# Transposed attention scores and their row maxima on 64-row tiles of TensorE, with the causal mask in two halves, and 12-column values

## The chip, the cores and the metric

One NeuronCore of a Trainium2 chip runs the whole program. The metric is the device time of one execution in microseconds (us); lower is better. The kernel before takes 1025.08 us as the median of three runs (1024.88 to 1026.16).

## The reference

The input is x of shape 4 x 512 x 128 in float32, four independent batches. Two layers follow each other, each of them a residual sum of an attention and a feed-forward part on the layer-normalised input:

```python
xn = layernorm(x)
x = x + L0_attn(xn) + L0_ffn(xn)      # 16 heads of 8, rope, causal softmax; gated silu
xn = layernorm(x)
x = x + L1_attn(xn) + L1_ffn(xn)      # hierarchical attention, 16 heads of 64;
                                      # L1_ffn: causal attention, 16 heads of 4, rope,
                                      # then 8 experts, top 2 of them
```

What matters here are the two plain causal attentions, that of `L0_attn` (head width 8) and that inside `L1_ffn` (head width 4):

```python
scores = einsum('bhqd,bhkd->bhqk', q, k) * SCALE      # masked where key > query
attn = softmax(scores)
out = einsum('bhqk,bhkd->bhqd', attn, v)
```

## The kernel before

**Operands.** `q` and `k` are split into bfloat16 parts (high, middle, low) and stacked along the contraction, so that one bfloat16 product gives scores of float32 quality. The stack of a head takes up to 50 rows. Two heads lie above each other in the 128 partitions, head `r = 0` in rows 0 to 63 and head `r = 1` in rows 64 to 127 (`SLOT = 64`). In `ks` both heads of a pair are filled. In `qs` each head has a column block of its own (`C * r + c`), whose other 64 rows were set to zero in the setup; a product over all 128 rows so yields the scores of head `r` alone. Rows 48 and 49 of a slot hold the negated row maximum of the query in `qs` (two bfloat16 parts, `m_hi` and `m_lo`) against ones in `ks`, so that the transposed scores come out with their maximum already taken off.

**An attention** has G = 4 groups `g` of four heads. For each group there are 16 row maxima (`SOFT`): `scores_q` multiplies one block of 128 queries with the `(t + 1) * 128` keys up to it, adds the mask by a second product of the identity `ident_b` with `hidden[:, 0]` on the last 128 columns, and VectorE reduces the result to one column of `maxima` (`row_maxima`, L1189). When a group's 16 are there they are transposed on TensorE (`turn_maxima`, L1453), negated on VectorE and sent into `qs` by DMA.

**A step** (32 of them in an attention, 8 a group, `i // 2` is the key block `kb`) makes the transposed scores of one head pair and one block of 128 keys: `scores_k` issues two products (L1463), one for each head, of `512 - 128 * kb` columns, and two mask products (L1466) of 128 columns with `hidden[:, 1]`. ScalarE takes both heads' scores in one exponential (L855), a block of up to 1024 columns, from one of two places of two banks. `weigh` (L1478) multiplies the exponentials with the values `v_aug`, 32 columns for each head (head width, ones for the sum, and padding), each head into its own 32 output partitions. The weighings of two steps are issued together every second step, three steps late (`LAG`), as eight products.

**Order.** Of the 64 maxima of an attention the first 32 (`AHEAD`) are made before the steps, the other 32 beside steps 0 to 15, two a step (`maximum_beside`, `places_beside`): in an even step one before and one behind `scores_k`, in an odd step one between `scores_k` and the weighings and one behind these. They alternate between two PSUM banks, so a maximum's product waits for the reduction of the one before the last. `TURN = (0, 3, 1, 2)` is the order of the widths: 128, 512, 256, 384 keys. In steps 16 to 31 only `scores_k`, the weighings and one transpose of a group's output (L1487, four products of float32, step 5 of the next group) are left; in the second attention of a batch these steps also carry the ending of the hierarchical attention (`ENDINGS`): per group four blocks `spread` of four transposes (L1508) and two blocks `hout` of 16 products (L1517). All engines work in the order in which their instructions are written down; a wait on TensorE holds up all that stands behind it there.

**Setup.** Gpsimd fills the constant tiles with memsets and two `affine_select`s, VectorE casts `ident_b`, and every engine waits for all of it (`SETUP_POOL`, `SETUP_DVE`).

## Time and profile before

| | |
|---|---|
| median of three runs | 1025.08 us |
| the profiled execution: its time, its span | 1026.91 us, 1025.0 us |
| mean granted TensorE clock | 0.975 |
| busy: TensorE products, weight loads | 911.8 us (89%), 561.6 us (55%) |
| busy: VectorE, ScalarE, Gpsimd | 550.9 us (54%), 486.9 us (48%), 92.3 us (9%) |
| scores of the maxima L1444, their masks L1447 | 131.3 us, 108.9 us busy |
| transposed scores L1463, their masks L1466 | 105.4 us, 69.8 us busy |
| weighings L1478 | 95.2 us busy |
| reductions L1189 on VectorE | 229.8 us busy, waited 110.3 us for L1447 |
| exponentials L855 on ScalarE | 174.3 us busy, waited 166.1 us for L1466 |

Busy time of TensorE is modelled to the end of each product, so that the products of a stream overlap in it; how long one holds the engine is read from the starts of its followers. The time lies 1.9 us above the span, which runs from the first to the last instruction. The granted clock is 1.0 (2.4 GHz) or 0.5 (1.2 GHz) at any moment. The engines' names in the rows are PE (TensorE's products), PEld (its weight loads), DVE (VectorE), ACT (ScalarE), POOL (Gpsimd) and SP (the DMA queue of SyncE).

### The profile page before, as it was taken

To read this page: it belongs to the slowest core of one execution; us is meant where nothing else is said; L and a number is where in the kernel's file an instruction comes from. 1 tells how busy PE (TensorE), PEld (TensorE's weight loads), DVE (VectorE), ACT (ScalarE), POOL (GpSimd) and SP (SyncE) were. 2 spreads that over 40 slices of the span, in tenths; PEclk is the share of its full clock that TensorE was granted. 3 is DMA by queue.
4 is the path that set the end of the run, shared out by engine and by line. 5 is a ranking of instruction groups with operands and counts; after the bars stand their busy time and mean duration, and the time that the engine had idled before them with its cause. 6 is when DMAs were issued, how large, how long until landed. Compare 5 with 4: busy or idle time off the path is not lost.

```text
span 1025.0 us, 22897 instructions
## 1 busy us (share of the span) xinstructions
PE 911.8 (89%) x9381; PEld 561.6 (55%) x9496; DVE 550.9 (54%) x1517; ACT 486.9 (48%) x906; POOL 92.3 (9%) x167
## 2 busy tenths in 40 slices
PE   4488799899989999999999989999998989989797
PEld 2145366565554656656554656656454556656554
DVE  5472335665684535673686434664667253565243
ACT  1145277553236377643426457654414547655221
POOL 4000310000000211000000210100000031000000
PEclk9699699999999999999999999999999999999799
DMA  8300010001300020000400020000310011000000
GB/s 282 111 2 18 11 33 2 3 2 19 46 2 1 2 70 2 3 2 3 63 1 2 1 51 21 3 2 2 45 19 3 2 35 26 2 3 2 1 0 11
DMA packets 22743, 23.30 MB, mean 23 GB/s; under 512 B 5232, under 2 KB 21488, under 8 KB 22128
## 3 DMA queue, kind: packets, MB, share of 16 engines
q1 hardware_dynamic: 20192, 19.40, 8.2%
q10 hardware_dynamic: 2448, 2.43, 0.8%
q8 instruction: 75, 1.23, 0.5%
q14 instruction: 28, 0.23, 0.1%
HBM read 9.24 MB, written 1.05 MB: 10 GB/s over the span
## 4 chain that ended last, share of the span: by engine, by line
PE 72%; DVE 12%; ACT 8%; issue 4%; DMA 1%; ACTq 1%; POOL 1%; SPq 0%; DVEq 0%; POOLq 0%
PE psum L1568 10%; PE psum L1478 8%; PE psum L1714 6%; PE psum L1444 6%; DVE maxima L1189 5%; PE psum L1463 5%; PE psum L1774 4%; PE psum L1581 4%; PE psum L1720 4%; PE psum L1740 3%; PE psum L1517 3%; PE psum L1447 2%; PE psum L1466 2%; DVE wide L1287 2%; PE psum L1487 2%
## 5 line engine op out<-in xcount | busy, mean ns | idle before, releaser
L1189 DVE TENSOR_REDUCE maxima<-psum 128x1 f32<-128x128 f32 (+3 forms) x512 | 229.8, 484 | 111.5 <-PE psum L1447 110.3
L855 ACT ACTIVATE probs<-psum 128x1024 f32<-128x1024 f32 (+3 forms) x256 | 174.3, 705 | 166.1 <-PE psum L1466 166.1
L1444 PE MATMUL psum<-ks,qs 128*128 128x128 bf16 (+3 forms) x469 | 131.3, 301 | 26.6 <-DMA ks<-parts 11.2
L1568 PE MATMUL psum<-hT,w_w 128*128 128x512 f32 x256 | 125.4, 614 | 3.8 <-DVE wide L1287 3.4
L1447 PE MATMUL psum<-hidden,ident_b 128*128 128x128 bf16 x512 | 108.9, 221 | 8.4 <-DVE maxima L1189 6.5
L1463 PE MATMUL psum<-qs,ks 128*128 128x256 bf16 (+3 forms) x488 | 105.4, 297 | 9.7 <-DVE maxima L1189 3.6
L1444 PEld LDWEIGHTS psum<-ks,qs 128*128 128x128 bf16 x512 | 49.5, 98 | 111.0 <-DVE maxima L1189 73.2
L1478 PE MATMUL psum<-probs,v_aug 128*32 128x512 f32 (+3 forms) x1024 | 95.2, 444 | 0.0
L1011 ACT ACTIVATE a_bd<-sT 32x256 f32<-32x256 f32 x192 | 78.7, 410 | 2.5
L1581 PEld LDWEIGHTS psum<-w_w,wide 128*128 128x128 f32 x512 | 64.2, 192 | 23.7 <-issue 19.0
L1581 PE MATMUL psum<-w_w,wide 128*128 128x128 f32 x512 | 69.4, 279 | 3.5 <-issue 3.5
L1714 PE MATMUL psum<-xn1T,w_qkv 128*128 128x512 f32 x128 | 68.5, 643 | 3.9 <-DVE x L1103 3.9
L1466 PE MATMUL psum<-hidden,ident_b 128*128 128x128 bf16 x512 | 69.8, 220 | 0.2 <-issue 0.2
L1568 PEld LDWEIGHTS psum<-hT,w_w 128*128 128x128 f32 x256 | 44.5, 194 | 45.1 <-issue 32.8
L1466 PEld LDWEIGHTS psum<-hidden,ident_b 128*128 128x128 bf16 x512 | 47.6, 98 | 25.5 <-issue 1.1
L1447 PEld LDWEIGHTS psum<-hidden,ident_b 128*128 128x128 bf16 x512 | 50.8, 99 | 18.3 <-issue 13.9
L1774 PE MATMUL psum<-a_bd,v_h 128*64 128x128 f32 (+3 forms) x1024 | 58.6, 256 | 0.0
L1774 PEld LDWEIGHTS psum<-a_bd,v_h 128*64 128x64 f32 x1024 | 49.5, 137 | 12.5 <-issue 7.0
L1463 PEld LDWEIGHTS psum<-qs,ks 128*128 128x128 bf16 x512 | 40.3, 99 | 28.2 <-ACT probs L855 15.0
L885 ACT ACTIVATE xn<-psum 128x512 f32<-128x512 f32 x32 | 19.1, 598 | 71.8 <-PE psum L1568 71.8
L1368 DVE TENSOR_TENSOR s<-psum,w_band 128x256 f32<-128x256 f32 x48 | 20.2, 421 | 58.2 <-PE psum L1740 58.2
L1714 PE MATMUL psum<-coarse,w_qkv 128*128 128x256 f32 x128 | 43.2, 420 | 9.1 <-ACT kT L979 3.4
(148 smaller groups left out, 1208.1 us busy)
## 6 DMA issues: line engine op xcount, KB each, us to landing
w_w<-in_w SPq DMA_DIRECT2D x3, 1024.0 KB, 8.5
qs<-parts SPq DMA_DIRECT2D x48, 64.0 KB
ks<-parts SPq DMA_DIRECT2D x36, 64.0 KB
w_qkv<-in_qkv SPq DMA_DIRECT2D x1, 1536.0 KB, 6.9
qs<-parts SPq DMA_DIRECT2D x48, 32.0 KB
ks<-parts SPq DMA_DIRECT2D x48, 32.0 KB
x_sb<-in_x SPq DMA_DIRECT2D x4, 256.0 KB, 3.0
qs<-m_hi SPq DMA_DIRECT2D x64, 2.0 KB
```

What stands on the lines that cost most here:

```text
L855: act.activation(probs[:, n % P_RING, :, 0:width], psum[:, k:k + R, 0:width], ACT.Exp, scale=(1.0 / HD0, 1.0 / HD1 ** 0.5)[a])\
L1011: ins = act.activation(a_bd[rows, u % 2, :, rows], sT[rows, u % 2, :, :], ACT.Exp, scale=HDH ** -0.5)
L1189: dve.tensor_reduce(maxima[:, g % 2, at:at + 1], s, AX.X, ALU.max)\
L1444: pe.matmul(psum[:, k, 0:(t + 1) * P], qs[:, C * r + c, t * P:(t + 1) * P], ks[:, c, 0:(t + 1) * P], start=True, stop=True)
L1447: pe.matmul(psum[:, k, t * P:(t + 1) * P], ident_b[:, :], hidden[:, 0, :], start=False, stop=True, skip_group_check=True).then_inc(*ends(b ...
L1463: pe.matmul(psum[:, k + r, 0:N - kb * P], ks[:, c, kb * P:(kb + 1) * P], qs[:, C * r + c, kb * P:N], start=True, stop=True)
L1466: ins = pe.matmul(psum[:, k + r, 0:P], ident_b[:, :], hidden[:, 1, :], start=False, stop=True, skip_group_check=True)
L1478: ins = pe.matmul(psum[32 * j:32 * j + 32, k, kb * P:N], v_aug[:, kb, g * GH + j, :], probs[:, n % P_RING, r, 0:N - kb * P], start=(kb == ...
L1568: ins = pe.matmul(psum[:, k + i, :], w[("w1", "w3")[i]][:, e, fc * P:(fc + 1) * P], hT[:, :], start=True, stop=True)
L1581: ins = pe.matmul(psum[:, k, t * P:(t + 1) * P], wide[:, 2 * (e % 2) + fc, t * P:(t + 1) * P], w["w2"][:, e * FC1 + fc, :], start=(t == 0 ...
L1714: pe.matmul(psum[:, k, 0:n], lhs, rhs, start=True, stop=True).then_inc(*ends(b, *key))
L1774: ins = pe.matmul(to, v, rhs, start=(t == 0), stop=(level == LEVELS), skip_group_check=True)
```

## The change

Four edits:

- `scores_k` uses only the 64 rows of head `r` for its product, weights and moving operand alike. The mask becomes two products for each head, also on 64 rows: `ident_h[rows, half, :]` is an identity of 64 rows at columns `64 * half`, so half 0 masks keys 0 to 63 in the first 64 queries of the block and half 1 masks keys 64 to 127 in all 128. The order is: both heads' scores, both heads' half 0, both heads' half 1.
- `scores_q` does the same for the 32 maxima made beside the steps: one product on 64 rows and two half masks of 128 and 64 columns, all for one head. The 32 ahead of the steps keep 128 rows and one mask of 128 columns.
- The maxima now alternate between the heads, `r = i % 2`, with the widths of head 0 in the order 0, 3, 1, 2 and of head 1 in the order 3, 0, 2, 1 (`place_of`). In a cycle of four steps the widths beside a step are 128 and 512, 512 and 128, 256 and 384, 384 and 256. The columns of `maxima` hold what they held.
- `v_aug` is 12 columns wide in place of 32, and a weighing writes 12 partitions of its 32.

In the setup on Gpsimd the memsets of `v_aug` and `hidden` are smaller, two more are added, and five `affine_select`s, each waiting for the one before, take the place of two; VectorE makes four more casts, for `ident_h`.

```diff
+import itertools
 from contextlib import ExitStack
...
 MT_AT = 6
-TURN = (0, 3, 1, 2)
+TURN = ((0, 3, 1, 2), (3, 0, 2, 1))
+def place_of(i):
+    r, k = i % R, i // R
+    return r, k // T, TURN[r][k % T]
 LAG = 3
...
-        hidden = sb("hidden", [P, 2, P], BF16)
+        hidden = sb("hidden", [P, P], BF16)
+        ident_h = sb("ident_h", [P, 2, P], BF16)
+        hidden_h = sb("hidden_h", [P, 2, 2, P], BF16)
...
         probs = sb("probs", [P, P_RING, R, N])
-        v_aug = sb("v_aug", [P, T, H, 32])
+        v_aug = sb("v_aug", [P, T, H, 12])
         o_sb = sb("o_sb", [P, N])
...
             pool.memset(coarse[:, :, 2 * P - BLOCK:2 * P], 0.0).then_inc(setup_pool[0], 1)
-            pool.memset(hidden[:, :, :], 0.0).then_inc(setup_pool[0], 1)
-            pool.wait_ge(setup_pool[0], 5)
-            for k, sign in enumerate((-1, 1)):
-                pool.affine_select(out=hidden[:, k, :], in_=hidden[:, k, :], compare_op=ALU.is_ge, fill=NEG,
-                                   base=0, pattern=[[sign, P]], channel_multiplier=-sign)\
+            pool.memset(hidden[:, :], 0.0).then_inc(setup_pool[0], 1)
+            pool.memset(hidden_h[:, :, :, :], 0.0).then_inc(setup_pool[0], 1)
+            pool.memset(ident_h[:, :, :], 0.0).then_inc(setup_pool[0], 1)
+            pool.wait_ge(setup_pool[0], 7)
+            pool.affine_select(out=hidden[:, :], in_=hidden[:, :], compare_op=ALU.is_ge, fill=NEG,
+                               base=0, pattern=[[-1, P]], channel_multiplier=1).then_inc(setup_pool[0], 1)
+            for k, (r, (by, sign)) in enumerate(itertools.product(range(R), enumerate((-1, 1)))):
+                to = hidden_h[SLOT * r:SLOT * r + SLOT, by, :, :]
+                pool.wait_ge(setup_pool[0], 8 + k)
+                pool.affine_select(out=to, in_=to, compare_op=ALU.is_ge, fill=NEG, base=0,
+                                   pattern=[[-sign * SLOT, 2], [sign, P]], channel_multiplier=-sign)\
                     .then_inc(setup_pool[0], 1)
...
             dve.tensor_copy(ident_b[:, :], w["ident"][:, :]).then_inc(setup_dve[0], 1)
+            dve.wait_ge(setup_pool[0], 7)
+            for r, half in itertools.product(range(R), range(2)):
+                rows = slice(SLOT * r, SLOT * r + SLOT)
+                dve.tensor_copy(ident_h[rows, half, SLOT * half:SLOT * half + SLOT], w["ident"][rows, rows])\
+                    .then_inc(setup_dve[0], 1)
             for name in ("gate", "up", "down"):
...
-                t = TURN[i % T]
-                width, at = (t + 1) * P, i // T * T + t
+                r, cc, t = place_of(i)
+                width, at = (t + 1) * P, (r * (GH // R) + cc) * T + t
                 s = psum[:, bank(b, "smax", a, g, i), 0:width]
...
-            def scores_q(b, a, g, i):
-                r, cc, t = i // (SOFT // R), i // T % (GH // R), TURN[i % T]
+            def scores_q(b, a, g, i, beside):
+                r, cc, t = place_of(i)
                 c = g * GH // R + cc
                 k = product(b, "smax", a, g, i)
-                pe.matmul(psum[:, k, 0:(t + 1) * P], qs[:, C * r + c, t * P:(t + 1) * P],
-                          ks[:, c, 0:(t + 1) * P], start=True, stop=True)
-                pe.matmul(psum[:, k, t * P:(t + 1) * P], ident_b[:, :], hidden[:, 0, :], start=False, stop=True,
-                          skip_group_check=True).then_inc(*ends(b, "smax", a, g, i))
+                rows = slice(SLOT * r, SLOT * r + SLOT) if beside else slice(0, P)
+                pe.matmul(psum[:, k, 0:(t + 1) * P], qs[rows, C * r + c, t * P:(t + 1) * P],
+                          ks[rows, c, 0:(t + 1) * P], start=True, stop=True)
+                if not beside:
+                    pe.matmul(psum[:, k, t * P:(t + 1) * P], ident_b[:, :], hidden[:, :], start=False, stop=True,
+                              skip_group_check=True).then_inc(*ends(b, "smax", a, g, i))
+                    return
+                for half in range(2):
+                    n = t * P + SLOT * half
+                    ins = pe.matmul(psum[:, k, n:(t + 1) * P], ident_h[rows, half, :],
+                                    hidden_h[rows, 0, half, SLOT * half:P], start=False, stop=(half == 1),
+                                    skip_group_check=True)
+                ins.then_inc(*ends(b, "smax", a, g, i))
...
                 for r in range(R):
-                    pe.matmul(psum[:, k + r, 0:N - kb * P], ks[:, c, kb * P:(kb + 1) * P],
-                              qs[:, C * r + c, kb * P:N], start=True, stop=True)
-                for r in range(R):
-                    ins = pe.matmul(psum[:, k + r, 0:P], ident_b[:, :], hidden[:, 1, :], start=False, stop=True,
-                                    skip_group_check=True)
+                    rows = slice(SLOT * r, SLOT * r + SLOT)
+                    pe.matmul(psum[:, k + r, 0:N - kb * P], ks[rows, c, kb * P:(kb + 1) * P],
+                              qs[rows, C * r + c, kb * P:N], start=True, stop=True)
+                for half in range(2):
+                    n = SLOT * (half + 1)
+                    for r in range(R):
+                        rows = slice(SLOT * r, SLOT * r + SLOT)
+                        ins = pe.matmul(psum[:, k + r, 0:n], ident_h[rows, half, :], hidden_h[rows, 1, half, 0:n],
+                                        start=False, stop=(half == 1), skip_group_check=True)
                 ins.then_inc(*ends(b, "st", a, g, i))
...
                     j = R * cc + r
-                    ins = pe.matmul(psum[32 * j:32 * j + 32, k, kb * P:N], v_aug[:, kb, g * GH + j, :],
+                    ins = pe.matmul(psum[32 * j:32 * j + 12, k, kb * P:N], v_aug[:, kb, g * GH + j, :],
                                     probs[:, n % P_RING, r, 0:N - kb * P], start=(kb == 0), stop=(kb == T - 1),
...
                     pe.wait_ge(*nth(stack_in[a], b, 16 * STACK_DMAS[a]))
-                scores_q(b, a, g, i)
+                scores_q(b, a, g, i, n >= AHEAD[a])
                 if g and i == MT_AT:
...
 ROUTE_STEPS = 2 * T + 12
-SETUP_DVE = 3 + 4
-SETUP_POOL = 7
+SETUP_DVE = 3 + 4 + 4
+SETUP_POOL = 12
```

## Rows read from the trace of the kernel before

**Rows 1.** Busy time by stage: start:end, length, each engine, then the granted clock.

```profile
63.20:73.90 10.70, 9.85 (x100) 5.07 (x97) 7.68 (x18) 5.97 (x9) 0.00 (x0) 1.00 0.01 3
...
228.10:240.20 12.10, 12.10 (x115) 8.78 (x114) 3.17 (x6) 5.76 (x9) 0.66 (x1) 1.00 0.01 2
```

**Rows 2.** Reductions of the row maxima, a group for each width.

```profile
L1189 DVE TENSOR_REDUCE maxima<-psum 128x1 f32<-128x512 f32 x128 | 88.1, 688 | 23.4 <-PE psum L1447 23.1
L1189 DVE TENSOR_REDUCE maxima<-psum 128x1 f32<-128x384 f32 x128 | 70.7, 553 | 32.0 <-PE psum L1447 31.6
L1189 DVE TENSOR_REDUCE maxima<-psum 128x1 f32<-128x256 f32 x128 | 52.6, 411 | 2.0 <-PE psum L1447 1.8
L1189 DVE TENSOR_REDUCE maxima<-psum 128x1 f32<-128x128 f32 x128 | 36.3, 284 | 54.2 <-PE psum L1447 53.8
```

**Rows 3.** Timeline, first batch, steps with maxima beside (start, length, engine, line).

```profile
62.21 1.07 PE L1478 MATMUL psum<-probs,v_aug 128*32 128x512 f32 x8
...
63.20 0.10 PEld L1444 LDWEIGHTS psum<-ks,qs 128*128 128x128 bf16 x1 [0.84 <-DVE maxima L1189]
...
65.91 0.34 PE L1444 MATMUL psum<-ks,qs 128*128 128x384 bf16 x1
...
66.08 0.22 PE L1447 MATMUL psum<-hidden,ident_b 128*128 128x128 bf16 x1
...
66.34 0.76 DVE L1189 TENSOR_REDUCE maxima<-psum 128x1 f32<-128x384 f32 x2 [0.58 <-PE psum L1447]
...
66.95 0.10 PEld L1444 LDWEIGHTS psum<-ks,qs 128*128 128x128 bf16 x1 [0.49 <-DVE maxima L1189]
...
67.44 1.02 DVE L1189 TENSOR_REDUCE maxima<-psum 128x1 f32<-128x512 f32 x2 [0.34 <-PE psum L1447]
...
67.72 0.64 PE L1478 MATMUL psum<-probs,v_aug 128*32 128x256 f32 x8
...
68.29 0.10 PEld L1444 LDWEIGHTS psum<-ks,qs 128*128 128x128 bf16 x1 [0.41 <-DVE maxima L1189]
```

**Rows 4.** Timeline, first batch, steps without maxima.

```profile
80.15 1.94 ACT L855 ACTIVATE probs<-psum 128x1024 f32<-128x1024 f32 x2 [1.41 <-PE psum L1466]
...
86.86 0.11 PEld L1463 LDWEIGHTS psum<-qs,ks 128*128 128x128 bf16 x2 [0.41 <-ACT probs L855]
...
87.61 1.94 ACT L855 ACTIVATE probs<-psum 128x1024 f32<-128x1024 f32 x2 [0.78 <-PE psum L1466]
...
91.69 0.60 ACT L855 ACTIVATE probs<-psum 128x512 f32<-128x512 f32 x1 [0.24 <-PE psum L1466]
...
93.64 0.66 ACT L855 ACTIVATE probs<-psum 128x256 f32<-128x256 f32 x2 [0.86 <-PE psum L1466]
```

**Rows 5.** Timeline, TensorE alone, around products on 64 rows.

```profile
243.31 1.02 PE L1595 MATMUL psum<-xnT,w_qk 128*128 128x512 f32 x2
...
243.75 0.59 PE L1595 MATMUL psum<-xnT,w_qk 128*128 128x512 f32 x1
...
244.27 1.16 PE L1622 MATMUL psum<-w_up,aoT 64*128 64x128 f32 x8
...
245.35 0.70 PE L1595 MATMUL psum<-xnT,w_qk 128*128 128x512 f32 x1
```

**Rows 6.** Timeline, second attention: transposes of the hierarchical ending between two steps.

```profile
228.43 0.61 PE L1508 MATMUL psum<-w_ident,rot 128*128 128x128 f32 x4
```

**Rows 7.** Groups by form: products on tiles of 64 rows by 32 columns.

```profile
L1740 PE MATMUL psum<-kT,qT 64*32 64x32 f32 x1536 | 19.0, 199 | 3.7 <-ACT kT L979 3.6
```

**Rows 8.** Groups by form: weight loads of 32 and of 16 columns.

```profile
L1478 PEld LDWEIGHTS psum<-probs,v_aug 128*32 128x32 f32 x1024 | 21.0, 108 | 16.9 <-issue 7.5 <-ACT probs L855 2.1
...
L1453 PEld LDWEIGHTS psum<-w_ident,maxima 128*16 128x16 f32 x32 | 2.9, 89 | 1.9 <-issue 1.6
```

**Rows 9.** Timeline of the setup, and the first 128-column score group.

```profile
8.30 0.55 POOL L722 TENSOR_SCALAR_AFFINE_SELECT hidden<-hidden 128x128 bf16<-128x128 bf16 x2 [0.24 <-POOL hidden L719]
...
L1444 PE MATMUL psum<-ks,qs 128*128 128x128 bf16 x128 | 28.9, 226 | 16.8 <-DMA ks<-parts 11.2 <-DVE maxima L1189 4.8
```

## The prediction

> **What bounds the kernel now.** I read the stages first, then the groups by form, then the timeline of one step pair in each stage; busy shares alone mislead here. Both attentions of a batch have three stages: the maxima ahead (unchanged by this edit but for their order), 16 steps with maxima beside, 16 steps without.
>
> Beside the maxima, eight steps take 10.70 us, in which TensorE is busy 9.85, VectorE 7.68 and ScalarE 5.97 [rows 1]. Nobody is full; what bounds is a ring. The timeline shows it [rows 3]: a product of 384 keys starts at 65.91, its mask at 66.08, its reduction at 66.34 (0.43 after the product); the next product for that bank starts 66.95, which is the reduction's 0.553 [rows 2] and 0.06 more, and its own reduction starts at 67.44. Two reductions last 0.76, not 0.553 + 0.284, so they hide about 0.07 of each other. From 66.95 to 68.29 TensorE is the bound: maximum, scores, maximum, weighing. So each pair of steps is about 1.05 us paced by VectorE's latency plus a stretch paced by TensorE's columns. With the costs worked out below that stretch is 0.27 + 0.22 + 0.165 + 0.10 + 0.57 = 1.33 for the pair just read (1.34 measured), and 1.65, 1.43 and 1.97 for the others, the last with a transpose of maxima on top, 0.1. 4 x 1.05 + 6.48 = 10.68, against the 10.70 measured.
>
> Without maxima in the first attention, a group takes 7.46 us (80.15 to 87.61) [rows 4]. ScalarE is full only over the 512 and 384 blocks (1.94 for two of the former); before the 256, 128 and next 512 blocks it waits 0.24, 0.86 and 0.78 for the masks, so there TensorE is the bound. In the second attention these groups take 12.10 us and TensorE is busy in all of it [rows 1].
>
> **The change, part by part.** A bfloat16 product holds TensorE for its columns at 2.4 GHz: 384 columns took 0.17 [rows 3]. Let w be a step's 512, 384, 256 or 128 columns.
>
> *Scores of a step.* Before: 2w + 256 columns, 0.54, 0.44, 0.33, 0.22 us. After, if the two heads run side by side: w + 64 + 128 columns, 0.30, 0.25, 0.20, 0.14. That is 0.24, 0.19, 0.13, 0.08 less, twice a group: 1.28 us. Do tiles run side by side? Column tiles do: eight weighings of 512 float32 columns take 0.99 (62.21 to 63.20; 256 columns 0.57, so 128 and 384 near 0.35 and 0.78) [rows 3], 0.12 each, where one full product of that length takes 0.44 [rows 5]. Row tiles are only mixed with them in the hierarchical scores, 12 ns each of busy time where one lasts 199 [rows 7], which does not separate the two. I take side by side; the lower bound of the gain is none at all, and then the step costs 2w + 384 columns, 0.05 more than before.
>
> *A maximum beside.* Before w + 128 columns, after w + 192, all in one head: 0.14, 0.20, 0.25, 0.30 in place of 0.11, 0.165, 0.22, 0.27. About 0.03 more for each of 16 a group, on the ring at both ends.
>
> *Changes of tile shape.* This speaks against the change. Between two 512-column float32 products and a 64-row product 0.96 passes where the two take 2 x 0.44 [rows 5], so about 0.09 is lost, and the next 128-row product shows 0.70 where 0.59 is usual, 0.11 for a float32 load that no longer hides. The Trainium skill, "TensorEngine Tiling (Array Packing)", Key Properties, says that changing the mode drains the engine; the row agrees in kind, and by the rule alone no size follows. From 64-row scores to weighings the count of changes stays (128-row to 32-column before). New are those around full-array products: I take 0.09 into bfloat16 products and 0.14 into transposes. Bounds: nothing, if they are hidden by waits, and 0.2 each.
>
> *Sixteen steps beside.* I walk the ring with these: a product waits for the reduction of the one before the last + 0.06; its reduction starts 0.22 after its last column; reductions follow each other at 0.62, 0.48, 0.34, 0.21. With the new widths, head 1's products fall in the order 512, 128, 384, 256. In the steps of 512 and 384 columns the intervals between them are 1.35 (TensorE: 0.30 + 0.30 + 0.30 + 0.10 + weighing of 128 columns 0.35), 0.98 (VectorE), 1.84 (TensorE: 0.25 + 0.25 + 0.25 + 0.10 + 0.99) and 0.98 (both): 5.15. In those of 256 and 128: 0.88, 1.69, 0.70, 1.31: 4.58. Together 9.73 against 10.70, so -0.97. New shape changes: one around the transpose of maxima, 0.1, and two around the output transposes in half of the groups or more, 0.23. I take -0.70 a group, 16 groups: -11.2. Bounds -1.0 and -0.3, thus -16 to -5.
>
> *Sixteen steps without, first attention.* TensorE's part of the ring loses 0.19 + 0.26 + 0.16 + 0.24 = 0.85, but ScalarE becomes the bound at the 256 block, where its wait was only 0.24; following it on, the next first exponential comes 0.72 earlier, and 0.63 after one change of shape. The second group ends without a successor and saves about 0.5. I take -1.05 an attention, four of them: -4.2. Bounds -1.5 and -0.4.
>
> *Sixteen steps without, second attention.* All 1.28 is on the path. But the transposes stand between steps (one block at 228.43 [rows 6]) and the output products behind weighings; eight changes a group are new, six at 0.09 and two at 0.14: 0.82. Net -0.46, eight groups: -3.7. Bounds -8 and +1. The sums of the ending, once an attention in step 2, add 0.2 each: +0.8.
>
> *Twelve columns.* A 32-column float32 load takes 108 ns, a 16-column one 89 [rows 8]. Eight loads stand before the eight products and overlap them; at most 0.02 of each of 128 is seen: I take -0.5, between 0 and -2.5.
>
> *Setup.* Two selects took 0.55 [rows 9]; three more, on twice the elements, and waits between them are some 1.5 us, four small casts about 0.5, less what the smaller fill of `v_aug` gives back. VectorE, which sets out on the first batch behind both, is late by 0.5. What hides it is the 11.2 us wait for the stacks' DMAs before the first scores [rows 9], where transfers of the weights keep the queues full; that start also moves if they do not. I take +0.3, between 0 and +1.
>
> *The 32 maxima ahead* keep columns and products; three banks in the first attention keep VectorE fed in the new order too. Nothing, within 0.5 a batch.
>
> Sum: -11.2 - 4.2 - 3.7 + 0.8 - 0.5 + 0.3 = -18.5. From the profiled execution's 1026.9 that is 1008.4; it lies 1.8 above the median, so 1006.6 for the median: I say 1006.5.
>
> **Rivals.**
> *No side by side (slower).* If two 64-row products on different halves take turns, each step costs 0.05 more, 256 steps 13.7; maxima +0.03 for 256 is +7; new changes of shape, 0.2 x 16 + 0.82 x 8 + 0.8 + 0.7, +11. A quarter hides in waits: +24, 1049. It decides from the point where less than a third of the second head is overlapped. For it: no row shows row tiles alone. Against: column tiles and the mixed ones do overlap. Chance 0.10.
> *Shape changes dearer.* At 0.2 and more each, also between the short products and the weighings, the gain in the second attention is gone and half of that beside: -7, 1018. Chance 0.17, and 0.05 that it comes to nothing, 1024 to 1027.
> *Shape changes hidden.* If they fall into waits and maxima of the two heads overlap at step ends, -18.5 - 11 = -29: 996. Chance 0.13.
> *The clock falls.* With fewer columns streamed, TensorE might be granted 1.2 GHz in the first attention's last steps: eight groups, some 2.5 us each, +20 on the forecast, 1026. Against it: the clock is 1.00 in all stages of [rows 1], one of which has waits in half of its pairs. Chance 0.04.
>
> **How the numbers follow.** The forecast has 0.51 (its own range 998 to 1014). The range runs from the hidden rival's 994 to 1025, beyond the dear one's; left out are no overlap, the clock's worst and a little below. A measurement tells 0.2%, 2 us. Faster by more: forecast, hidden, dear and part of the remainder, 0.82. Same 0.04. Slower 0.14.
>
> **What would show it.** In the timeline the two L1463 products of a step should start within 0.05 of each other, and the step's scores to the last mask should span 0.30 less a mask's length for 512 columns. Eight steps beside should take about 10.0 us, VectorE's idle before L1189 should shrink from 110 us to some 90, ScalarE's wait for masks from 166 to about 145. In the second attention without maxima, a group should take 11.6, with gaps of 0.1 at L1508. If that group is above 12.1, shape changes are dearer than taken; if the second L1463 starts a whole length behind the first, the main term is wrong. The first `L1189` should come no more than 1 us later.

## The result, and the profile after

The changed kernel takes 1019.81 us (median of five runs, 1017.78 to 1021.09), the kernel before 1025.08 in the same comparison. The ratio is 0.993, 95% interval 0.9913 to 0.9947. It is faster, but by 5.3 us and not by the 18.5 forecast. The profiled execution took 1017.78 us with a span of 1016.0, 9.0 less than the span before.

Where are those 9.0 us? The starts of the reductions ahead of the steps and of the exponentials cut both traces into the same stages. A stage with maxima beside runs from the first exponential of an attention to its seventeenth, one without from there to the start of its last. Sums over the four batches, in us:

| stage | before | after | difference |
|---|---|---|---|
| 16 steps beside maxima, first attention | 85.33 | 79.27 | -6.1 |
| 16 steps beside maxima, second attention | 92.65 | 95.55 | +2.9 |
| steps without maxima, first attention | 55.27 | 52.72 | -2.6 |
| steps without maxima, second attention | 88.24 | 86.92 | -1.3 |
| start of the last reduction ahead of the steps to the first exponential | 15.77 | 13.66 | -2.1 |
| the rest, the setup in it | 687.7 | 687.9 | +0.2 |

One row has the wrong sign. The busy times of its four stretches, before (start:end, length, engines, and behind them the granted clock, the DMA share and GB/s), the second attention of the first batch and the first attention of the second batch:

```profile
192.60:215.76 23.16, 21.62 (x201) 12.09 (x204) 16.54 (x40) 11.61 (x18) 0.00 (x0) 1.00 0.01 2
...
298.70:319.82 21.12, 19.65 (x186) 10.34 (x188) 15.80 (x39) 11.47 (x18) 0.00 (x0) 1.00 0.01 2
```

After, all four second attentions, then the same first attention:

```profile
189.70:213.95 24.25, 22.12 (x267) 12.55 (x267) 16.43 (x40) 11.39 (x19) 0.00 (x0) 0.86 0.01 2
426.93:452.77 25.84, 23.66 (x267) 13.86 (x267) 16.52 (x40) 11.39 (x18) 0.00 (x0) 0.80 0.01 2
665.56:688.29 22.73, 20.57 (x267) 11.82 (x267) 16.27 (x40) 11.38 (x18) 0.00 (x0) 0.92 0.01 3
901.26:923.99 22.73, 20.67 (x267) 11.91 (x267) 16.28 (x40) 11.39 (x19) 0.00 (x0) 0.92 0.01 2
...
295.97:315.86 19.89, 17.74 (x255) 9.62 (x252) 16.08 (x40) 11.18 (x18) 0.00 (x0) 1.00 0.01 2
```

Where the clock is 1.00, 21.12 us became 19.89. In the second attention 23.16 became 24.25, 25.84, 22.73 and 22.73, and the clock is 0.86, 0.80, 0.92 and 0.92: part of each stretch runs at 1.2 GHz, which none of the four did before. The page of the profile shows two of these falls as eights among the nines in its row of the TensorE clock in 40 slices (the sixes and the seven stand in the row of the kernel before too):

```profile
PEclk9699699899999999989999999999999999999799
```

The first of these falls, closer: the stretch ahead of it, and the stretch at the low level.

```profile
190.20:193.60 3.40, 2.72 (x39) 2.31 (x34) 2.38 (x5) 2.31 (x3) 0.00 (x0) 1.00 0.00 0
193.70:200.50 6.80, 6.66 (x52) 3.34 (x55) 3.15 (x9) 1.76 (x3) 0.00 (x0) 0.50 0.02 4
```

The same stretch in the kernel before, as there from 0.5 to 3.9 us behind the first exponential, with TensorE busy for 3.27 us and the clock held:

```profile
193.10:196.50 3.40, 3.27 (x29) 2.23 (x26) 2.56 (x5) 2.37 (x3) 0.00 (x0) 1.00 0.02 5
```

And what TensorE did just ahead of the fall (the three costliest of five groups of products between 190.2 and 193.6):

```profile
L1467 PE MATMUL psum<-ks,qs 64*128 64x512 bf16 (+3 forms) x5 | 1.6, 318 | 1.3 <-DVE maxima L1211 0.7 <-ACT wide L828 0.6
L1532 PE MATMUL psum<-a_sum,w_scatter 128*128 128x16 f32 x12 | 1.6, 269 | 0.0
L1475 PE MATMUL psum<-hidden_h,ident_h 64*128 64x128 bf16 (+1 forms) x10 | 1.2, 202 | 0.0
```

TensorE was busy for 2.72 of 3.40 us by its records, but with little to stream: twelve of the sixteen products L1532 (the hierarchical sums of step 2), each with a full 128 x 128 float32 weight load for 16 columns, and the short 64-row scores.

The other falls did not all come there. The 3.4 us ahead of the second and of the third:

```profile
425.77:429.17 3.40, 2.09 (x33) 1.52 (x33) 1.78 (x4) 2.97 (x4) 0.00 (x0) 1.00 0.02 5
668.12:671.52 3.40, 3.40 (x39) 2.46 (x34) 2.05 (x6) 1.62 (x2) 0.00 (x0) 1.00 0.00 0
```

The longest fall, 10.2 us, began at 429.17, 2.2 us into the steps and 0.7 before the first of the sums (429.88), where TensorE had waited much. The third and the fourth, 3.4 us each, began 1.2 to 1.4 us behind the end of the sixteen sums, and TensorE had been busy for all of the 3.4 us ahead. So neither the sums nor idle time stood just ahead of every fall.

The tiles themselves do what was hoped. A step without maxima in the second attention:

```profile
226.03 0.10 PEld L1494 LDWEIGHTS psum<-qs,ks 64*128 64x128 bf16 x2
...
226.26 0.25 PE L1500 MATMUL psum<-hidden_h,ident_h 64*128 64x64 bf16 x4
...
226.44 0.66 PE L1542 MATMUL psum<-w_ident,rot 128*128 128x128 f32 x4
...
227.03 0.39 PE L1494 MATMUL psum<-qs,ks 64*128 64x512 bf16 x2
...
227.13 0.69 DVE L1290 TENSOR_TENSOR wide<-psum,wide 128x512 f32<-128x512 f32 x1 [1.60 <-PE psum L1542]
...
227.88 0.66 PE L1542 MATMUL psum<-w_ident,rot 128*128 128x128 f32 x4
```

The two products of 512 columns last 0.39 as a group, which is what the record of one alone lasts (386 ns), and their masks start 0.23 behind the first: they run side by side. Another finding, at the end of the maxima of the first attention:

```profile
77.35 0.28 PE L1467 MATMUL psum<-ks,qs 64*128 64x256 bf16 x1
...
77.36 0.39 PE L1494 MATMUL psum<-qs,ks 64*128 64x512 bf16 x1
...
77.47 0.24 PE L1475 MATMUL psum<-hidden_h,ident_h 64*128 64x128 bf16 x2
...
77.55 0.38 PE L1494 MATMUL psum<-qs,ks 64*128 64x512 bf16 x1
```

In the program the product of a maximum (L1467, head 1) is followed by its two masks (L1475) and only then by the scores (L1494, head 0 first). The first L1494 starts 0.01 behind the maximum's product and 0.11 ahead of the masks: a product on the other 64 rows passes those that wait for theirs. The order in which the instructions are written down, by which the section on the kernel before goes, is not kept to the letter there.

### The profile page after: what moved, and what is told of

Read it like the earlier page. It is cut to its first block, busy times and chain, and to the rows that moved or that the text cites. A ratio compares the mean times of both kernels' runs of the same rounds, so it can differ in the third digit from the quotient of the medians.

```text
span 1016.0 us, 24512 instructions
## 1 busy us (share of the span) xinstructions
PE 894.2 (88%) x10216; PEld 543.8 (54%) x10264; DVE 552.1 (54%) x1521; ACT 485.0 (48%) x906; POOL 93.2 (9%) x172
## 4 chain that ended last, share of the span: by engine, by line
PE 68%; DVE 14%; ACT 9%; issue 4%; DMA 1%; ACTq 1%; POOL 1%; SPq 0%; DVEq 0%; POOLq 0%
PE psum L1602 10%; PE psum L1512 7%; DVE maxima L1211 7%; PE psum L1748 6%; PE psum L1467 6%; PE psum L1808 4%; PE psum L1615 4%; PE psum L1754 4%; PE psum L1774 3%; PE psum L1551 3%; PE psum L1494 3%; PE psum L1521 2%; PE psum L1542 2%; DVE wide L1309 2%; PE psum L1500 2%
## 5 line engine op out<-in xcount | busy, mean ns | idle before, releaser
L872 ACT ACTIVATE probs<-psum 128x1024 f32<-128x1024 f32 (+3 forms) x256 | 171.4, 705 | 159.9 <-PE psum L1500 159.0
L1467 PE MATMUL psum<-ks,qs 64*128 64x128 bf16 (+7 forms) x512 | 143.6, 312 | 40.6 <-DVE maxima L1211 21.7
L1467 PEld LDWEIGHTS psum<-ks,qs 64*128 64x128 bf16 (+1 forms) x512 | 47.3, 96 | 124.3 <-DVE maxima L1211 70.1
L1494 PE MATMUL psum<-qs,ks 64*128 64x256 bf16 (+3 forms) x512 | 96.4, 307 | 10.6 <-ACT probs L872 6.9
L1512 PE MATMUL psum<-probs,v_aug 128*12 128x512 f32 (+3 forms) x1024 | 96.5, 448 | 0.5
L1500 PE MATMUL psum<-hidden_h,ident_h 64*128 64x64 bf16 (+1 forms) x1024 | 83.0, 206 | 0.0
L1500 PEld LDWEIGHTS psum<-hidden_h,ident_h 64*128 64x128 bf16 x1024 | 63.3, 96 | 9.2 <-issue 0.3
L1475 PE MATMUL psum<-hidden_h,ident_h 64*128 64x128 bf16 (+1 forms) x512 | 60.4, 209 | 0.0
L1470 PE MATMUL psum<-hidden,ident_b 128*128 128x128 bf16 x256 | 54.3, 222 | 0.0
L1494 PEld LDWEIGHTS psum<-qs,ks 64*128 64x128 bf16 x512 | 36.0, 95 | 32.1 <-ACT probs L872 20.2
```

Source lines behind the costliest of these rows:

```text
L872: act.activation(probs[:, n % P_RING, :, 0:width], psum[:, k:k + R, 0:width], ACT.Exp, scale=(1.0 / HD0, 1.0 / HD1 ** 0.5)[a])\
L1467: pe.matmul(psum[:, k, 0:(t + 1) * P], qs[rows, C * r + c, t * P:(t + 1) * P], ks[rows, c, 0:(t + 1) * P], start=True, stop=True)
L1475: ins = pe.matmul(psum[:, k, n:(t + 1) * P], ident_h[rows, half, :], hidden_h[rows, 0, half, SLOT * half:P], start=False, stop=(half == 1) ...
L1494: pe.matmul(psum[:, k + r, 0:N - kb * P], ks[rows, c, kb * P:(kb + 1) * P], qs[rows, C * r + c, kb * P:N], start=True, stop=True)
L1500: ins = pe.matmul(psum[:, k + r, 0:n], ident_h[rows, half, :], hidden_h[rows, 1, half, 0:n], start=False, stop=(half == 1), skip_group_che ...
L1512: ins = pe.matmul(psum[32 * j:32 * j + 12, k, kb * P:N], v_aug[:, kb, g * GH + j, :], probs[:, n % P_RING, r, 0:N - kb * P], start=(kb == ...
```

## The experiments

There are twelve, all timed against the kernel before, whose median in these comparisons was 1026.1 to 1026.9 us. In the fences below each line is a window over the 16 steps beside maxima of one attention, as above, unless said otherwise. Of each kernel one execution was profiled, and the falls of the clock differ from execution to execution, so counts of falls are those of one execution.

**Parts of the change.** First, the order of the maxima and the 12 columns without any tile (`only_order`). Where `tiled_k` is false, `scores_k` issues the 128-row products and masks of the kernel before:

```diff
+def tiled_k(a, n):
+    return False
+def tiled_q(a, n):
+    return False
...
+                if not tiled_k(a, g * STEPS + i):
+                    for r in range(R):
+                        pe.matmul(psum[:, k + r, 0:N - kb * P], ks[:, c, kb * P:(kb + 1) * P],
+                                  qs[:, C * r + c, kb * P:N], start=True, stop=True)
...
-                scores_q(b, a, g, i, n >= AHEAD[a])
+                scores_q(b, a, g, i, tiled_q(a, n))
```

> Edit: the changed kernel with every score on 128 rows and one full mask again; what is left of the change is the order of the maxima (heads in turn, widths 0,3,3,0,1,2,2,1) and the 12-column values. By the ring of my forecast with the old lengths (0.54, 0.44, 0.33, 0.22 for a step; 0.11 to 0.27 for a maximum) the balanced order gives little: steps beside 10.5 to 10.7 us a group, time 1022 to 1026 us. Rival: the order itself carries the gain beside the maxima (9.99 us a group in the changed kernel): about 1014 us.

Measured: 1023.87 us, ratio 0.9972 (0.9959 to 0.9986).

```profile
192.00:214.88 22.88, 21.65 (x204) 11.94 (x204) 16.85 (x40) 11.55 (x19) 0.00 (x0) 1.00 0.01 3
...
297.40:318.21 20.81, 19.74 (x189) 10.18 (x188) 16.16 (x39) 11.32 (x18) 0.00 (x0) 1.00 0.01 2
```

The clock is 1.00 in all eight stages, and each gains 0.3 (0.12 of it is the columns' part, below). The rival is out: the order does not carry the gain.

The reverse, tiles and 12 columns with the old order of heads and widths (`old_order`):

```diff
-    r, k = i % R, i // R
-    return r, k // T, TURN[r][k % T]
+    return i // (SOFT // R), i // T % (GH // R), (0, 3, 1, 2)[i % T]
```

> Edit: the changed kernel with the maxima in the order of the kernel before (one head after the other, widths 0,3,1,2). If alternating the heads lets neighbouring maxima and scores overlap on different rows, the groups beside take 0.2 to 0.5 us more than 9.70 and 10.19 us; if the tiles alone do it, they stay within 0.1 us of these.

Measured: 1037.79 us, ratio 1.0094 (1.0057 to 1.0131), slower than before.

```profile
191.11:219.17 28.06, 26.27 (x267) 14.31 (x267) 16.53 (x39) 11.61 (x19) 0.00 (x0) 0.76 0.01 2
...
917.88:942.38 24.50, 22.20 (x267) 12.33 (x267) 16.38 (x39) 11.51 (x18) 0.00 (x0) 0.93 0.01 2
...
301.48:322.39 20.91, 18.69 (x255) 10.05 (x253) 15.67 (x40) 11.44 (x17) 0.00 (x0) 1.00 0.01 2
```

At clock 1.00 the first attention takes 20.91, 1.0 more than in the changed kernel: tiles with the columns gain 0.2 of 21.12, the order with the columns 0.3, all together 1.2. Tiles and order need each other. The passing of products above offers a reason, but the edit changes the widths' order along with that of the heads, and no run separates the two. And in the second attention the clock is at 0.76 in three batches: 28.06 us. The time is 10.9 us above the 1026.94 of the kernel before. An estimate: had the four second attentions taken the 23.16 of before in place of 108.6 together, the profiled span of 1034.4 would be 1018.4, so the clock turns a gain into a loss.

The transposed scores alone on tiles, the maxima on 128 rows (`only_transposed`):

```diff
+def tiled_k(a, n):
+    return True
+def tiled_q(a, n):
+    return False
...
-                scores_q(b, a, g, i, n >= AHEAD[a])
+                scores_q(b, a, g, i, tiled_q(a, n))
```

> Edit: the changed kernel with all maxima on 128 rows; only the transposed scores of the steps stay on 64-row tiles. If a change between 64-row and 128-row products costs 0.09 us, two or more new ones in each of the 16 steps beside maxima cost about 0.18 a step, half of it on the path: a group beside takes 10.4 to 10.9 us, and the time is 1018 to 1028 us; the steps without maxima stay as in the changed kernel (7.00 and 12.60 us). Rival, that such changes are nearly free: a group beside takes under 10.0 us and the time lies below that of the changed kernel, 1015 or less.

Measured: 1026.23 us, ratio 0.9992 (0.9977 to 1.0007), no difference.

```profile
194.59:220.40 25.81, 24.75 (x236) 11.16 (x236) 17.12 (x40) 11.55 (x19) 0.00 (x0) 0.87 0.01 2
434.40:457.45 23.05, 21.89 (x236) 10.15 (x236) 16.97 (x40) 11.54 (x19) 0.00 (x0) 1.00 0.01 1
...
302.33:323.43 21.10, 20.14 (x222) 8.27 (x223) 16.59 (x40) 11.31 (x18) 0.00 (x0) 1.00 0.01 2
```

21.10 in the first attention, 10.55 a group, within the 10.4 to 10.9 expected. It is 0.3 more than in `only_order`, whose order is the same. Beside maxima, side by side scores bring nothing when each step has to change from 128-row to 64-row products and back; the steps without maxima keep their gain, 7.00 and 12.54 a group. The clock falls here too, in two of four second attentions and in one first, which in the profiled execution cost 6.6 us against the same stages with the clock held, so the time of this kernel is not a price of the shape changes alone.

The values' columns alone, in the kernel before (`only_values`):

```diff
-        v_aug = sb("v_aug", [P, T, H, 32])
+        v_aug = sb("v_aug", [P, T, H, 12])
```

> Edit: the kernel before with the values' operand 12 columns wide in place of 32, nothing else. Forecast: at most 0.02 us in each of 128 weighings; time within 2 us of the kernel before, the steps without maxima 7.43 to 7.47 us a group in the first attention.

Measured: 1024.54 us, ratio 0.9972 (0.9955 to 0.9988), 2.4 us below and so a little more than the 2 us expected. Beside maxima it saves 0.12 an attention:

```profile
193.58:216.62 23.04, 21.90 (x204) 11.87 (x204) 16.52 (x40) 11.59 (x18) 0.00 (x0) 1.00 0.01 2
...
299.41:320.41 21.00, 20.04 (x189) 10.11 (x188) 15.78 (x39) 11.46 (x18) 0.00 (x0) 1.00 0.01 2
```

**The clock.** The first four steps of the second attention back on 128 rows (`wide_start`):

```diff
+def tiled_k(a, n):
+    return a == 0 or n >= 4
+def tiled_q(a, n):
+    return n >= AHEAD[a] + 8 * a
```

> Edit: in the second attention the first four steps, and the eight maxima beside them, go back to products on 128 rows with one mask of 128 columns; all else is the changed kernel. Theory A (the clock): the stretches at 1.2 GHz at the start of the second attention's steps, 3.4 to 10.2 us in each batch, cost 1.5 us for 3.4 us, some 10.7 us in the profiled execution, and come from the 64-row products with which those steps now begin after the hierarchical stage. Then the granted clock stays at 2.4 GHz there, the first group of each second attention takes 11.5 us or less (12.75 to 15.85 in the changed kernel, 12.46 before), and the time is about 1010 us. Theory B (the changes of tile shape cost more than forecast, the clock's stretches are harmless): the group stays near 12.7 or longer, the time is 1019 to 1022 us.

Measured: 1015.35 us, ratio 0.988 (0.9863 to 0.9896).

```profile
191.96:215.50 23.54, 21.62 (x254) 11.62 (x254) 16.71 (x40) 11.40 (x18) 0.00 (x0) 0.93 0.01 2
429.81:451.89 22.08, 20.10 (x254) 11.33 (x254) 16.57 (x40) 11.41 (x18) 0.00 (x0) 1.00 0.01 2
...
297.51:318.77 21.26, 19.12 (x255) 10.11 (x252) 16.16 (x40) 11.18 (x18) 0.00 (x0) 0.92 0.01 2
```

Better than the changed kernel by 4 us although tiles are taken away, which theory B did not allow, but not 1010. Three second attentions hold the clock, and two of them take 22.08; the first group of these was 11.96, above the 11.5 that I had written. The third takes 23.32 with the clock at 1.00, so a longer stage is not always the clock's doing. Of its 1.2 us more, 0.9 lie where the scores of the second group wait for the DMA that carries the group's maxima into `qs` (start, length, and the wait in brackets):

```profile
913.45 0.39 PE L1515 MATMUL psum<-qs,ks 64*128 64x512 bf16 x2 [0.75 <-DMA qs<-m_lo]
```

And now the clock falls in two first attentions that had held it (0.92, 21.26), 1.6 and 2.0 us into their steps, where there are no sums: the stretch with the sums is not the only place.

All sixteen sums moved from step 2 to step 7 (`sums_late`):

```diff
-ENDINGS = {2: ("asum",), 14: ("widen",)}
+ENDINGS = {7: ("asum",), 14: ("widen",)}
```

> Edit: the changed kernel with the 16 products of the hierarchical sums (16 columns each, full 128-row weights) moved from step 2 to step 7 of the second attention. Theory A in its form that these loads of weights with few columns, right behind a thin stretch of 64-row products, let the clock fall: separated from it the clock holds, and the time is 1009 to 1013 us. Theory A in the form that the thin stretch at steps 0 to 3 is enough by itself: the clock still falls in some batches, 1015 to 1020 us. Theory B: no difference, 1019 to 1021 us.

Measured: 1016.1 us, ratio 0.9895 (0.988 to 0.9911).

```profile
190.13:211.87 21.74, 19.65 (x267) 11.80 (x267) 16.45 (x40) 11.19 (x19) 0.00 (x0) 1.00 0.01 3
424.79:447.51 22.72, 20.84 (x267) 12.34 (x267) 16.64 (x40) 11.24 (x18) 0.00 (x0) 0.92 0.01 2
```

The fall moved with the sums, from the first group into the second, in three of four batches; the fourth held. It begins 3.5 us behind the first of the sums. A short fall costs 1.0 here. The same sums in four parts, at steps 4, 6, 8 and 10, in the changed kernel (`sums_spread`) and, as a control, in the kernel before (`before_spread`):

```diff
-ENDINGS = {2: ("asum",), 14: ("widen",)}
+ENDINGS = {14: ("widen",)}
+for piece in range(T):
+    ENDINGS[4 + 2 * piece] = ("asum", piece)
```

> Edit: the changed kernel with the 16 products of the hierarchical sums in four parts of four, at steps 4, 6, 8 and 10 of the second attention, in place of all at step 2. Theory A: the clock falls right behind the stretch that holds all 16 of them (2.0 us of 16-column products under full weight loads) together with the short 64-row scores; spread out, it stays at 2.4 GHz through every second attention, the first group takes 11 to 12 us there in all four batches (12.7 to 15.9 in the changed kernel), and the time is 1007 to 1012 us. Rival: the 64-row scores alone are thin enough; the clock falls somewhere else among the steps in about as many batches, and the time is 1015 to 1020 us.

> Edit: the kernel before, with the same 16 products in four parts at steps 4, 6, 8 and 10. The clock does not fall there in the kernel before, so by theory A the move gains nothing by itself: 1024 to 1027 us. Rival, that the move helps through the ring of the maxima and not through the clock: 1018 us or less.

Measured: 1015.95 us, ratio 0.9887 (0.9872 to 0.9902) for the first, 1026.83 us, ratio 0.9997 (0.9988 to 1.0006) for the control.

```profile
193.50:215.91 22.41, 20.25 (x267) 11.88 (x267) 16.53 (x40) 11.50 (x19) 0.00 (x0) 1.00 0.01 3
...
664.13:687.91 23.78, 21.63 (x267) 12.37 (x267) 16.63 (x40) 11.50 (x19) 0.00 (x0) 0.93 0.01 2
```

```profile
195.54:218.67 23.13, 21.96 (x204) 12.04 (x204) 16.63 (x40) 11.61 (x18) 0.00 (x0) 1.00 0.01 2
```

The control speaks for the clock: the move is worth nothing where the clock holds anyway (23.13 for 23.16) and 4 us where it does not. Three of four second attentions hold the clock now. The time is at the level of the rival all the same, because a fall remains in one of them, 2.1 us into its steps and ahead of all sums, and others came in two first attentions (0.85 and 0.92), and because four breaks of the steps cost 0.7 each attention: 22.41 where all at once took 21.74. In two parts, at steps 5 and 9 (`sums_halves`):

```diff
+for piece in range(2):
+    ENDINGS[5 + 4 * piece] = ("asum", 2 * piece, 2 * piece + 1)
```

> Edit: the changed kernel with the 16 products of the hierarchical sums in two parts of eight, at steps 5 and 9 of the second attention. Two earlier edits bound it: all at step 7 took 21.7 us for the first two groups where the clock held and 22.7 where it fell in the second; four parts took 22.4 with the clock held. Theory A: half the stretch of 16-column products at a time leaves the clock at 2.4 GHz in three or more of the four second attentions, and the two groups take 21.7 to 22.1 us: time 1012 to 1015 us. Rival, that every break of the steps by full-array products costs a fixed time whatever the clock does: 22.3 or more, 1016 us or above.

Measured: 1015.28 us, ratio 0.9902 (0.9885 to 0.9918), the profiled execution 1011.7 in span.

```profile
191.01:214.06 23.05, 20.83 (x267) 11.94 (x267) 16.37 (x40) 11.18 (x18) 0.00 (x0) 0.93 0.01 2
428.36:450.14 21.78, 19.38 (x267) 11.52 (x267) 16.37 (x40) 11.18 (x19) 0.00 (x0) 1.00 0.01 3
...
296.08:317.35 21.27, 19.13 (x255) 9.94 (x252) 16.18 (x40) 11.18 (x18) 0.00 (x0) 0.92 0.01 2
```

As theory A had it for the second attention, 21.78 in three of four. But three first attentions lost the clock, and the median of the time lies just above theory A's 1012 to 1015.

The opposite way to the same end is to stream more. Added mask products in the last 12 maxima ahead and in steps 0 to 2 of the second attention (`filled`; `filled_spread` has the sums in four parts as well, `filled_steps` only the added masks in the steps):

```diff
+                    for _ in range(2 if again else 0):
+                        pe.matmul(psum[:, k, t * P:(t + 1) * P], ident_b[:, :], hidden[:, :], start=False, stop=True,
+                                  skip_group_check=True)
...
-                for half in range(2):
+                for half in (0, 1) * (1 + 2 * (a == 1 and g * STEPS + i < 3)):
```

> Edit: the changed kernel with products that only add columns: the mask product of the last 12 maxima ahead of the steps is issued three times in place of once (128 columns each, adding a mask again changes no probability), and so are the half masks of the transposed scores in steps 0 to 2 of the second attention. Theory A: what TensorE streams before and at the start of the steps decides; with more columns there the clock falls in fewer of the eight step stages, and although work is added the time goes down from 1020 to 1010 to 1016 us. Theory B, that the time is lost to something else than the clock: each added product costs its columns where TensorE is the bound, and the time goes up by 1 to 3 us, to 1021 to 1023 us.

> Edit: the same added mask products and the hierarchical sums in four parts at steps 4, 6, 8 and 10. Theory A: no fall of the clock is left in any step stage after the first batch, and the time is 1008 to 1013 us, the lowest so far. Theory B: between sums_spread and 2 us above it, 1016 to 1018 us.

> Edit: the changed kernel with the half masks of the transposed scores issued three times in steps 0 to 2 of the second attention only (0.16 us a step of added columns), the sums at step 2 as in the changed kernel. Theory A, if columns right in the stretch before the fall suffice: the clock falls in at most two of the four first groups, 1012 to 1016 us. If the thin stretch ahead of the steps matters as much, it falls as in the changed kernel, in three or four of four, and the time is 1018 to 1022 us.

Measured: all of them 1018.1 us, ratio 0.9928 (0.9906 to 0.995); with the sums in four parts 1017.48, ratio 0.9915 (0.9897 to 0.9934); those in the steps alone 1017.37, ratio 0.9916 (0.9902 to 0.9929).

```profile
192.07:214.12 22.05, 19.88 (x283) 11.71 (x283) 16.49 (x40) 11.40 (x18) 0.00 (x0) 1.00 0.01 3
...
664.65:687.92 23.27, 21.36 (x283) 12.20 (x283) 16.53 (x40) 11.44 (x19) 0.00 (x0) 0.93 0.01 3
...
296.50:316.39 19.89, 17.75 (x255) 9.62 (x252) 16.07 (x40) 11.18 (x18) 0.00 (x0) 1.00 0.01 2
```

```profile
192.16:214.88 22.72, 20.66 (x283) 12.17 (x283) 16.83 (x40) 11.54 (x18) 0.00 (x0) 1.00 0.01 3
428.66:451.09 22.43, 20.48 (x283) 12.14 (x283) 16.54 (x40) 11.54 (x18) 0.00 (x0) 1.00 0.01 3
```

```profile
191.66:215.24 23.58, 21.40 (x283) 12.01 (x283) 16.66 (x40) 11.40 (x18) 0.00 (x0) 0.93 0.01 2
429.35:452.37 23.02, 21.18 (x283) 12.25 (x283) 16.39 (x40) 11.44 (x18) 0.00 (x0) 0.93 0.01 2
```

With the full set the clock falls in one of four second attentions, 5.8 us in and so behind the sums, and in no first one; with the sums in parts as well it falls in none of the eight stages with maxima beside. So the clock held where products were added, and work added in places made the stage shorter: 22.05 with three times the half masks, against 22.73 to 25.84. But ahead of the steps the added masks cost 1.1 us in each second and 0.4 in each first attention, so the time is no better than with other cures. The filling in the steps alone left a fall in all four, each of the shortest kind, and in two first attentions. Neither theory had the 1018.1 of `filled`, whose ratio of 0.9928 is that of the changed kernel, 0.993. What was expected of `filled_spread`, 1008 to 1013 us, is refuted: it held the clock and was not faster. By the stages, the masks ahead cost 5 to 6 us, the sums in parts 0.4 in each second attention (22.43 for 22.06), and one fall in the steps without maxima of the last first attention about 0.9. The 1012 to 1016 us expected of `filled_steps` if masks in the steps were enough are missed as well.

All profiled executions taken together show two kinds of falls beside maxima. Of 21 in second attentions 19 began 1.2 to 3.5 us behind the first of sixteen sums in one piece (in `sums_halves` once behind eight); no kernel with the sums in four parts has one of these, and neither have the kernels on 128 rows (`only_order`, `only_values`, the kernel before), which have the sums in one piece. The other two, and all six in first attentions after the first batch, began 1.6 to 2.2 us into the steps, ahead of any sum; neither kernel with added masks ahead of the steps has one. Of the kernels with tiles only `filled_spread` has both cures, and only it shows neither kind. These are counts of one execution for each kernel. No experiment tells how much of the effect of the masks comes from the added columns and how much from the stage starting a little later, and what exactly makes the clock fall stays open.

No kernel of these beats all others clearly: 1015.3 to 1016.1 us for four cures of one ill. Their ratios to the kernel before are 0.988 to 0.990 where the changed kernel has 0.993 (0.9913 to 0.9947), that is 3 to 5 us better, and the interval of `sums_halves` still touches the changed kernel's.

## Why the prediction was wrong, step by step

**The step that failed: the clock.** The prediction had it as a rival with a chance of 0.04, placed it in the first attention's last steps, and argued "the clock is 1.00 in all stages of [rows 1], one of which has waits in half of its pairs". It fell instead in the first eight steps of the second attention, in every batch, so a term that the sum put at nothing cost most of the difference. Two things were missed. The stages in rows 1 do not contain the place: neither the start of the steps nor the hierarchical sums, which the prediction mentions only as a change of tile shape. And the change itself makes TensorE's work thinner: that is its purpose, and 3.27 busy us of 3.40 became 2.72. Its price, from the profiled executions: four second attentions took 95.55 us, and with the clock held the same steps take at most 22.05 (`filled`, with work added) and 21.8 (`sums_halves`), so 7.4 to 8.4 us; going by the slope between falls of 6.8 and 10.2 us (24.25 and 25.84) it would be near 11. The profiled execution before had lost about 0.9 to a fall in its first batch that the one after did not have. Without these falls the difference of spans would be some 16 us, not 9.0, by this estimate; no run reached it. The difference of the medians is 4 us smaller still: the profiled execution after was the fastest of the five (1017.78 for a median of 1019.81) and the one before lay 1.8 above its median. The mean clock does not explain that, as it is 0.963 to 0.966 in all five, and no trace of the other runs shows the place.

By stages the sum of the forecast, -18.5, and the -9.0 of the spans part thus: the second attention's steps beside maxima fall 7.7 us short of theirs (-4.8 with the sums' +0.8, against +2.9), the steps without maxima 4.0 short, and the earlier first exponential, which had no term, gives 2.1 back. The other stages and terms differ by 0.5 or less.

**Side by side: right.** The two products of 512 columns end together in 0.39, and the masks start 0.23 behind them, as the term for the scores had it. The sign that the prediction named held.

**Sixteen steps beside maxima: right in size with the clock held.** Forecast 0.70 a group. At clock 1.00 the first attention gains 1.23 for two groups, 0.6 each, and the second 1.1 to 1.4. That is 9.3 to 10.4 us in all, about 1 of it from the 12 columns; the forecast was 11.2, less 0.8 for the sums. These took 1.76 us from the first of them to the next scores before and 1.89 after, and waited some 0.1 more ahead, so the 0.2 for them was right. The size is in part luck: the walk took the products as strictly in order, and only with the alternating heads does the gain come (`old_order`), which the prediction did not see. The earlier first exponential shows in the way from the first reduction to it as well, 245.5 us in the eight attentions where it was 247.4, at the edge of the 0.5 a batch that the prediction allowed. Of the signs, eight steps took 9.70 and 10.19 (10.0 named), but ScalarE's wait for masks fell only to 159.0 and not to 145.

**Changes of tile shape: right in kind, a little dearer.** In the step shown, the first scores start at 226.03 and the transposes at 226.44, 0.41 where the columns take 0.30; the transposes then need 0.59 to the next scores where 0.44 is usual. That is 0.26 for the pair of changes, 0.23 forecast. The Trainium skill, "TensorEngine Tiling (Array Packing)", Key Properties, says that changing the tiling mode drains the engine; the trace agrees with it by these 0.26 us. What many changes cost is seen in `only_transposed`: beside maxima, all that side by side scores gain.

**Steps without maxima, second attention: over-estimated.** Forecast -3.7, measured -1.3. "All 1.28 is on the path" was wrong in one place. Between the two transposes of a pair of steps 1.44 us pass after (226.44 to 227.88), and before it was

```profile
229.87 0.42 PEld L1508 LDWEIGHTS psum<-w_ident,rot 128*128 128x128 f32 x4 [0.20 <-DVE wide L1268]
```

also 1.44 behind 228.43 [rows 6]. The second block waits for VectorE to empty the bank of the first: L1290 starts at 227.13, lasts 0.69, and TensorE goes on at 227.88. Before there was such a wait already, of 0.20 by the row above. The 0.24 saved on the scores between them turned into more of that wait. Measured as in [rows 1], from the first scores (226.03) to the weighing at 237.96, the last group takes 11.93 where it took 12.10 and where 11.6 was named.

**Steps without maxima, first attention: over-estimated.** Forecast -4.2, measured -2.6. ScalarE became the bound earlier than reckoned:

```profile
80.36 2.65 ACT L872 ACTIVATE probs<-psum 128x768 f32<-128x768 f32 x4
...
85.05 1.94 ACT L872 ACTIVATE probs<-psum 128x1024 f32<-128x1024 f32 x2 [0.44 <-PE psum L1500]
```

Four exponentials follow each other without a wait, 2.65 us, where before there was a wait of 0.24 behind the second [rows 4]; a group takes 7.00 (78.05 to 85.05), forecast 6.83, and the last group saves 0.12, forecast 0.5.

**Twelve columns: under-estimated.** Forecast -0.5, bounds 0 and -2.5. `only_values` has -2.4 us between the medians, with an interval of 1.2 to 4.6; by its stages 0.12 beside maxima and about 0.05 without, in each of eight attentions, some 1.4.

**Setup: as bounded.** Forecast +0.3, bounds 0 and 1. The first statistics start 0.8 later and the first reduction at 43.29, 0.7 later; in the other kernels it lies between 42.5 and 45.0, with the old setup (42.55, 44.34, 44.99) as with the new, so the setup's part is lost in that scatter.

## What to carry to other kernels

Where half of the rows are empty, two products on 64-row tiles take about the time of one, but here the gain came only where their neighbours were on such tiles too and alternated between the halves; mixed with full-array products the changes of shape cost what the tiles brought. Before an edit that makes TensorE's work thinner, go through all stretches of the kernel that it touches, the start of a stage and its odd products above all, and put a price on a fall of the clock in each, even where the clock holds now. A short wait for a less loaded engine that empties a bank can hold up an engine that looks busy all the time.

## What the runs showed of the hardware that was not expected

The clock fell to its 1.2 GHz level behind stretches of 3.40 us in which TensorE was busy for 2.72, 2.09 and twice 3.40 us by its records, so busy time alone did not tell where it would fall. The four falls of the second attentions lasted 6.8, 10.2, 3.4 and 3.4 us, and a short one cost 0.9 to 1.5 us where the same stage was seen with and without it. Products on one half of the rows pass waiting ones on the other half: 0.11 us ahead of two masks that stand before them in the program.
